# Attention tiles scored two behind the projections, attended four behind in four PSUM banks, and an FFN spread over the tiles of a group

**Profile.** One profiled execution on the slowest core, in us unless ns is written; L12 is line 12 of the kernel. 1 busy time (PEld: TensorE's weight loads), 2 busy tenths in 40 slices (PEclk: granted clock), 3 DMA queues, 4 the chain that ended last, 5 costly groups with the idle time before them and its releaser, 6 DMA issues. The chain is left out here.

```text
span 3429.0 us, 147238 instructions
## 1 busy us (share of the span) xinstructions
PE 3166.3 (92%) x61920; PEld 2480.7 (72%) x61920; DVE 2566.3 (75%) x4192; ACT 2045.1 (60%) x3723; POOL 2352.1 (69%) x2485
## 2 busy tenths in 40 slices
PE   8999799999999998999998999998999999999996
PEld 6777677777777776777776777777777777777774
DVE  6666677777777777777777877777777778777774
ACT  4444466666666665666666665666656666656563
POOL 2222677776777776777777777877777777778772
PEclk9999899999999999999999999999999999999997
DMA  3000000000100000100000000000000000000000
GB/s 109 0 0 0 24 3 3 3 3 3 34 3 3 3 3 3 34 3 3 3 3 3 34 3 3 3 3 9 28 3 3 3 3 9 5 3 3 3 3 26
DMA packets 9189, 33.99 MB, mean 10 GB/s; under 512 B 1311, under 2 KB 3101, under 8 KB 7709
## 3 DMA queue, kind: packets, MB, share of 16 engines
q1 hardware_dynamic: 8172, 24.23, 2.0%
q10 hardware_dynamic: 432, 0.26, 0.0%
HBM read 22.39 MB, written 2.10 MB: 7 GB/s over the span
## 5 line engine op out<-in xcount | busy, mean ns | idle before, releaser
L1067 POOL TENSOR_TENSOR rcos<-rcos,rsin 128x512 f32<-128x512 f32 x768 | 958.6, 1276 | 84.9 <-DVE rsin L1135 84.5
L1072 POOL TENSOR_TENSOR rcos<-rcos,rn 128x1024 f32<-128x1024 f32 x384 | 730.8, 1903 | 15.0
L892 ACT ACTIVATE sq<-psum 128x512 f32<-128x512 f32 x768 | 459.0, 602 | 342.8 <-PE psum L713 312.4
L711 PE MATMUL psum<-wqkv_hi,xs_hi 128*128 128x512 f32 x1152 | 513.5, 446 | 47.3 <-DVE x L1204 18.7
L1135 DVE TENSOR_TENSOR rcos<-psum,tab 128x512 f32<-128x512 f32 x768 | 520.5, 678 | 35.8 <-ACT sq L892 29.9
L1135 DVE TENSOR_TENSOR rsin<-psum,tab 128x512 f32<-128x512 f32 x768 | 521.6, 679 | 0.0
L726 PE MATMUL psum<-ident_sb,rcos 128*128 128x128 f32 x3072 | 449.8, 280 | 62.7 <-POOL rcos L1072 62.7
L726 PEld LDWEIGHTS psum<-ident_sb,rcos 128*128 128x128 f32 x3072 | 351.1, 142 | 171.9 <-POOL rcos L1072 125.2
L783 PE MATMUL psum<-oT,wout_sb 128*128 128x128 f32 x3072 | 422.0, 287 | 48.3 <-issue 46.9
L713 PE MATMUL psum<-wqkv_hi,xs_lo 128*128 128x512 f32 x1152 | 460.5, 400 | 0.0
L712 PE MATMUL psum<-wqkv_lo,xs_hi 128*128 128x512 f32 x1152 | 457.6, 397 | 0.0
(11 more groups left out here) (118 smaller groups left out, 5280.6 us busy)
## 6 DMA issues: line engine op xcount, KB each, us to landing
wqkv_sb<-wqkv_dram SPq DMA_DIRECT2D x6, 1536.0 KB, 6.2
wout_sb<-wout_dram SPq DMA_DIRECT2D x6, 512.0 KB, 3.8
out_dram<-xin SPq DMA_DIRECT2D x8, 256.0 KB, 2.0
w_sb<-w_dram SPq DMA_DIRECT2D x6, 341.0 KB, 6.4
xin<-xT_in_dram SPq DMA_DIRECT2D x1, 1792.0 KB, 9.2
w_raw<-wi_dram SPq DMA_DIRECT2D x5, 256.0 KB, 2.7
w_raw<-wo_dram SPq DMA_DIRECT2D x5, 256.0 KB, 3.0
w_sb<-w_dram SPq DMA_DIRECT2D x6, 128.0 KB
```

The lines of the kernel that those rows point to most:

```text
L711: nc.tensor.matmul(psum[:, b, :], xs_hi[:, j % 2, :], wqkv_hi[:, w], start=True, stop=False)
L892: nc.scalar.activation(sq[:, c, :], psum[:, b, :], ACT.Square).then_inc(sq_done, 1)
L1067: last = nc.gpsimd.tensor_tensor(c[:, :, own], c[:, :, own], s[:, :, other], ALU.add)
L1072: return nc.gpsimd.tensor_tensor(t, t, rn[:, j % 2, HEADS * qk:HEADS * (qk + 1)].unsqueeze(2).to_broadcast([P, HEADS, HD]), ALU.mult)
```

**Old kernel.**

| | before |
|---|---|
| median of 3 runs | 3408.55 us (3399.73 to 3410.08) |
| the profiled execution's own time | 3430.78 us |
| its span in the profile | 3429.0 us |
| PE busy (TensorE, products) | 3166.3 us, 92% |
| PEld busy (TensorE, weight loads) | 2480.7 us, 72% |
| DVE busy (VectorE) | 2566.3 us, 75% |
| POOL busy (GpSimd) | 2352.1 us, 69% |
| ACT busy (ScalarE) | 2045.1 us, 60% |
| mean granted TensorE clock | 0.979 of full speed |

**Task.**

```python
def _dense(x, wi_, wo_):
    return jax.nn.relu(x @ wi_) @ wo_
# mixture: x is [128, 32, 128]
s0 = _dense(x, swi[0], swo[0]); s1 = _dense(x, swi[1], swo[1])
h = jax.nn.relu(jnp.einsum('bsd,bdf->bsf', x, wi[type_label]))
eo = jnp.einsum('bsf,bfd->bsd', h, wo[type_label])
w = softmax(relu(concat([eo[:, 0], s0[:, 0], s1[:, 0]]) @ g1) @ g2)
y = eo * w0 + s0 * w1 + s1 * w2
# then six layers on y; 16 heads of 64, one window of 32 tokens is a whole sample
def attn_layer(x, Wqkv, qs, ksc, Wo):
    q, k, v = jnp.split(x @ Wqkv, 3, -1)          # [.., 1024] each, split into heads
    q = l2norm(q) * qs; k = l2norm(k) * ksc
    q = q * cos * scale + rotate_half(q) * sin * scale
    k = k * cos * inv + rotate_half(k) * sin * inv
    out = local_attention(q, k, v)                # causal softmax(8 q k^T) v in the window
    return out @ Wo
def ffn_layer(x, g, bln, W1, b1, W2, b2):
    xn = (x - mu) / jnp.sqrt(var + 1e-05) * g + bln
    a, gate = jnp.split(xn @ W1 + b1, 2, -1)      # 341 each
    return a * jax.nn.gelu(gate, approximate=False) @ W2 + b2
for i in range(6):
    y = attn_layer(shift_tokens(y), ...) + y
    y = ffn_layer(shift_tokens(y), ...) + y
return x + y
```

**Change tried.** Transposes and scores of a tile come two tiles behind its projections instead of one, and they and attend are placed between the projections. Softmax's sums, division and transpose come three tiles behind, and attend and the output projection four behind. Attend walks the heads in two halves, and gives each of the four samples, 32 rows of the array, a PSUM bank of its own: the two of the scores and two of the ring of four. The ring gets two more uses in each tile. The mean and the variance of a group move to tile 0 of a turn, the normalization to tiles 1 and 2, three up products to tile 2 and three to tile 3 with the down product, and the FFN is one turn further behind. Three turns are unrolled ahead of the loop and two behind it, where one and one were. pT gets a second buffer. ScalarE takes norms and results in a new order, and GpSimd refines and multiplies the norms of a tile one tile later.

```diff
+START = 3
+QK_LAG, P_LAG, AT_LAG = 2, 3, 4
...
+def runs(it, j, lag):
+
+    return not isinstance(it, int) or 0 <= it * GT + j - lag < TURNS * GT
...
 def a_ring_keys():
     keys = []
     for j in range(GT):
-        keys += [("qkv", j, c) for c in range(6)]
+        keys += [("qkv", j, 0), ("qkv", j, 1), ("att", j, 0), ("att", j, 1), ("qkv", j, 2), ("qkv", j, 4), ("qkv", j, 5), ("qkv", j, 3)]
+        if j == 2:
+            keys += [("up", j, c) for c in range(3)]
         if j == 3:
-
-            keys += [None, None] + [("up", j, c) for c in range(6)] + [None, None, ("down", j, 0), None]
+            keys += [("up", j, c) for c in range(3, 6)]
+        if j == 3:
+            keys += [("down", j, 0), None]
     return keys
...
         keys += [("qkT", j, 0), ("qkT", j, 1)]
-        if j == 2:
+        if j == 0:
             keys += [("mean", j, 0)]
         keys += [("qkT", j, 2), ("qkT", j, 3)]
-        if j == 2:
+        if j == 0:
             keys += [("var", j, 0)]
         keys += [("wo", j, 0)]
...
-        pT = sbuf(ctx, "pT", [P, HEADS, SEQ])
+        pT = sbuf(ctx, "pT", [P, 2, HEADS, SEQ])
...
+                    if c == 5 and runs(it, j, AT_LAG):
+                        pe.wait_ge(oT_high_done, n - AT_LAG + 1)
...
                 def transpose_qk(it, j, f):
-                    m = it * GT + j - 1
-                    if f == 0:
-                        pe.wait_ge(q_ready, m + 1)
-                    if f == 2:
-                        pe.wait_ge(k_ready, m + 1)
+                    m = it * GT + j - QK_LAG
+                    pe.wait_ge((q_ready, k_ready)[f // 2], m + 1)
...
                 def score(it, j):
-                    m = it * GT + j - 1
+                    m = it * GT + j - QK_LAG
+                    pe.wait_ge(const_loaded, 80)
                     pe.wait_ge(s_done, known(m))
-                    pe.wait_ge(oT_done, known(m))
+                    pe.wait_ge(oT_done, known(m + 1 + QK_LAG - AT_LAG))
...
-                def attend(it, j, f):
-
-                    m = it * GT + j - 2
-                    if f == 0:
-                        pe.wait_ge(pT_done, known(m + 1))
-                        pe.wait_ge(s_done, known(m + 1))
-                        pe.wait_ge(const_loaded, 80)
-                    else:
-                        pe.wait_ge(av_full, known(m * 4 + 2))
-
-                    for hp in range(HP):
+                def attend(it, j, half):
+
+                    m = it * GT + j - AT_LAG
+
+
+                    if half == 0:
+                        pe.wait_ge(pT_done, m + 1)
+                        done = m + AT_LAG - QK_LAG
+                        pe.wait_ge(s_done, min(done, TURNS * GT) if isinstance(done, int) else done)
                         for o in range(2):
-                            t = slice(SEQ * (2 * f + o), SEQ * (2 * f + o + 1))
+                            key = ("att", j, o)
+                            pe.wait_ge(a_free[a_ring.bank(key)], a_ring.nth(key, it))
+                    a0 = a_ring.bank(("att", j, 0))
+                    for hp in range(4 * half, 4 * half + 4):
+                        for b in range(TB):
+                            t = slice(SEQ * b, SEQ * (b + 1))
                             for odd in range(2):
                                 hh = 2 * hp + odd
-                                at = f * HP * SEQ + SEQ * hp
                                 last = nc.tensor.matmul(
-                                    psum[64 * odd:64 * odd + 64, S0 + o, at:at + SEQ],
-                                    v_sb[t, (j - 2) % 4, hh * HD:(hh + 1) * HD], pT[t, HP * odd + hp, :],
+                                    psum[64 * odd:64 * odd + 64, (S0, S0 + 1, a0, a0 + 1)[b], SEQ * hp:SEQ * (hp + 1)],
+                                    v_sb[t, j, hh * HD:(hh + 1) * HD], pT[t, j % 2, HP * odd + hp, :],
                                     start=True, stop=True)
                             if hp == HP - 1:
                                 last.then_inc(av_full, 1)
...
                 def project_out(it, j):
-                    if j in (0, 2):
-                        pe.wait_ge(wout_loaded, known((((it * GT + j - 2) >> 5) + 1) * 16))
+                    if j == 0:
+                        pe.wait_ge(wout_loaded, (((it * GT - AT_LAG) >> 5) + 1) * 16)
                     b = x_ring.bank(("wo", j, 0))
                     pe.wait_ge(x_free[b], x_ring.nth(("wo", j, 0), it) - 1)
-                    pe.wait_ge(oT_done, known(it * GT + j - 1))
+                    pe.wait_ge(oT_done, it * GT + j - AT_LAG + 1)
+                    pe.wait_ge(oT_high_done, it * GT + j - AT_LAG + 1)
...
                 def turn(it):
-                    front = has_front(it)
                     for j in range(GT):
-                        cd, ef = has_cd(it, j), has_ef(it, j)
-                        mid, last = j == 2 and has_ffn(it), j == 3 and has_ffn(it)
-                        if front:
-                            for c in range(4):
-                                project(it, j, c)
-                        if cd:
+                        if runs(it, j, 0):
+                            project(it, j, 0)
+                        if runs(it, j, QK_LAG):
                             transpose_qk(it, j, 0)
+                        if runs(it, j, 0):
+                            project(it, j, 1)
+                        if runs(it, j, AT_LAG):
+                            attend(it, j, 0)
+                        if runs(it, j, QK_LAG):
                             transpose_qk(it, j, 1)
-                        if front:
+                        if runs(it, j, AT_LAG):
+                            attend(it, j, 1)
+                        if runs(it, j, 0):
+                            project(it, j, 2)
+                        if j == 0 and has_ffn(it):
+                            mean_x(it)
+                        if runs(it, j, QK_LAG):
+                            transpose_qk(it, j, 2)
+                        if runs(it, j, 0):
                             project(it, j, 4)
-                        if mid:
-                            mean_x(it)
-                        if cd:
-                            transpose_qk(it, j, 2)
-                        if ef:
-                            attend(it, j, 0)
-                        if cd:
+                            project(it, j, 5)
+                        if runs(it, j, QK_LAG):
                             transpose_qk(it, j, 3)
-                        if ef:
-                            attend(it, j, 1)
-                        if front:
-                            project(it, j, 5)
-                        if mid:
+                        if runs(it, j, 0):
+                            project(it, j, 3)
+                        if j == 2 and has_ffn(it):
+                            ffn_up(it, j, 0)
+                        if j == 0 and has_ffn(it):
                             mean_square(it)
-                        if last:
-                            ffn_up(it, j)
-                        if cd:
+                        if runs(it, j, QK_LAG):
                             score(it, j)
-                        if ef:
+                        if j == 3 and has_ffn(it):
+                            ffn_up(it, j, 1)
+                        if runs(it, j, AT_LAG):
                             project_out(it, j)
-                        if last:
+                        if j == 3 and has_ffn(it):
                             ffn_down(it, j)
...
-                def take_oT(it, j):
-                    m = it * GT + j - 2
-                    act.wait_ge(av_full, known(m * 4 + 4))
-                    nc.scalar.copy(oT[:, :, :].rearrange("p h (f o t) -> p o f h t", o=2, t=SEQ),
-                                   psum[:, S0:S0 + 2, :].rearrange("p o (f h t) -> p o f h t", f=2, t=SEQ)
-                                   ).then_inc(oT_done, 1)
+                def take_oT(it, j, f):
+                    m = it * GT + j - AT_LAG
+                    act.wait_ge(av_full, m * 4 + 4)
+                    bank = (S0, a_ring.bank(("att", j, 0)))[f]
+                    nc.scalar.copy(oT[:, :, 64 * f:64 * f + 64].rearrange("p h (o t) -> p o h t", t=SEQ),
+                                   psum[:, bank:bank + 2, 0:HP * SEQ].rearrange("p o (h t) -> p o h t", t=SEQ)
+                                   ).then_inc((oT_done, oT_high_done)[f], 1)
...
                 def transpose_p(it, j):
-                    m = it * GT + j - 2
+                    m = it * GT + j - P_LAG
                     dve.wait_ge(pn_done, known(m + 1))
-                    dve.wait_ge(av_full, known(m * 4))
-                    nc.vector.transpose(pT[:, :, :], p_sb[:, :, :]).then_inc(pT_done, 1)
+                    dve.wait_ge(av_full, known((m - 1) * 4))
+                    nc.vector.transpose(pT[:, (j - P_LAG) % 2, :, :], p_sb[:, :, :]).then_inc(pT_done, 1)
                 def rotary(it, j, c):
```

(112 more changed lines are left out.)

263 lines of the change are left out of this document (115 added, 148 removed).

**Forecast.** TensorE's in-order queue was taken as the bound: 15.7 us a tile less 0.3 and 1.0, with 0.3 to 0.4 given back and about 10 us of filling, net some 205 us, so 3,205 us, from 3,110 to 3,320.

**Effect.** Faster: a run takes 4.9% less time than it did.

| | before | after |
|---|---|---|
| median | 3405.49 us (4 runs, 3399.73 to 3410.08) | 3240.1 us (4 runs, 3238.13 to 3246.05) |
| ratio | | 0.9513, 95% interval 0.9485 to 0.9541 |
| the profiled execution's own time | 3430.78 us | 3238.13 us |
| its span | 3429.0 us | 3236.4 us |
| mean granted TensorE clock | 0.979 | 0.988 |

The change makes the kernel 4.9% faster, 165 us by the medians. The profiled execution of before, 3430.78 us, lies above its four runs, so the two spans lie 193 us apart; on the samples of the chip that ran the experiments the kernel before took 3,421 to 3,450 us.

What follows compares the result with a forecast made beforehand.

Steps and rivals of the forecast that it cites:

- the 10 us of filling: Start and end of the pipeline: two more tiles of lag cost about 10 us of filling and draining.
- The size of attend's gain: Attend's small products: at score's pace 2.26 us become 1.3 us, 1.0 us a tile, 185 us over 192 tiles.
- The transposes' wait for GpSimd: TensorE ahead of the transposes: 62.7 us idle go, 0.3 us a tile, with part of 47.3 us before the projections.
- What is given back: Ring of four banks, also carrying attend's results: new waits for free banks give back 0.3 to 0.4 us a tile.
- The spread of the FFN: FFN's up products: spreading moves work and removes some of VectorE's wait for the last ones; no size given.
- VectorE as the next limit: VectorE, busy 75% of the span, about 11.8 us of a tile, becomes nearly as long as TensorE.
- The strongest way to the other side: Attend: small weight loads keep its pace; ring waits exceed the transposes' wait by 0.4 us a tile; about 3,440 us; slower 0.05.

Runs made afterwards that it cites:

- the joined attend: The changed kernel, but both halves of attend follow each other after the second transpose, where a transpose stood between them: 3332.72 us, ratio 0.9704.

**Why the prediction was right, and which of its terms were not.**

The forecast was 3,205 us with a range of 3,110 to 3,320; the kernel took 3,240.1 us against 3,405.49, a ratio of 0.9513. Direction and range were right. It forecast a gain of 205 us and got 165, and several of its terms were off. They cancel in part: a tile gained 0.57 us in attend where 1.0 was forecast, 0.69 us in waits where 0.3 was, and gave back 0.52 us where 0.3 to 0.4 was, which leaves 0.89 us with the small rows. That the time came inside the range owes something to luck. The sum was also off by itself: 0.3 and 1.0 us less 0.3 to 0.4 make 0.9 to 1.0 us and not the 1.0 to 1.1 stated, which over 192 tiles, less the 10 us of filling, is some 3,225 to 3,245 us. No run measured the 10 us apart.

**The main cause is attend's pace, and the new order of stages that lets it use four banks.** With attend's order alone put back in the changed kernel (two samples, two groups of rows at once, in each half) the time rose from a ratio of 0.9513 to 0.9767, which is 87 us of the 165 (92 us over 44 turns of the traces); half of attend went from 0.86 back to 1.13 us. Its records show how: with two groups of rows four records start within 20 ns and then 38 ns pass, four in 59 ns; with four groups eight records start in the same 58 ns. The Trainium skill, TensorE: Matmul & The Clock Gate, section The mechanism (Part 3), says that a weight load overlaps products under way only where the group of rows differs; the trace agrees, in that a round over the groups takes 58 to 59 ns whether there are two of them or four. That pace holds for the first 32 records of a half alone. Soon behind them comes a step of 59 ns, and then records start 6 to 17 ns apart, the last 30 in 0.31 us, as score's do from its 35th record on (two every 17 ns). So in both the second part goes by another limit than the groups of rows, and a half takes 0.79 us. The banks in use at once changed together with the groups of rows, and no run tells the two apart. But the same attend alone in the kernel before made it 5.0% slower (ratio 1.0504), because TensorE waited 150 us for VectorE to free the two banks and the clock fell to 0.941. So attend's part was a gain only in the new order, as far as this was tried.

**The size of attend's gain was too large: 185 us forecast, 87 us when it is undone.** The step that failed set score's 128 records in 1.29 us as the aim for attend's two halves, and its start, 2.26 us, added up durations that overlap what follows by 0.07 us each. Attend went from 2.15 to 1.58 us a tile, 0.57 and not 1.0. Each half is a block of its own and takes 0.79 us from start to next start; both in one block take 1.42 us, so some 0.16 us is the price of the second block. The rest of the miss is that even in one block attend takes 1.42 us where score takes 1.22, counted the same way.

**The transposes' wait for GpSimd is gone, as forecast** (62.7 to 1.2 us idle). By the starts of TensorE's instructions that wait was worth more than the idle time that the page gives, some 91 us, because a busy PE hides part of it. The step from a projection to the mask's product (the product that adds the causal mask ahead of the scores) shrank too, from 1.03 to 0.60 us in the median, 45 us in all, which the forecast had left out, so that this term was sized too small: 0.69 us a tile in place of 0.3. That is the other part of the gain. Taken alone it was none: with the wait taken away in the kernel before (transposes of other data) the time rose by 2.4%, since TensorE then stood still in the scores, 98.8 us in all, and the clock fell to 0.948. But those pauses end 1.37 us behind a packet of code, and the edit had also shortened TensorE's code, so this run doesn't price the wait. A lag of one with all else of the change was not tried, so how much the lag brings by itself stays open.

**What is given back was sized too small and named wrongly.** The forecast was 0.3 to 0.4 us a tile for free banks, and the up and down products took 0.52 us a tile more. Waits that end with a free bank are a small part of it: TensorE's weight loads stand idle for ScalarE's copy of v ahead of the second up product for 41.2 us, and did so for 20.2 us before, 0.11 us a tile more. The larger part is pauses that no semaphore ends, 95 us over 44 turns before and 186 after, 0.52 us a tile more. They end 1.4 us behind the landing of a packet of instructions, they stand whole multiples of 256 instructions apart in TensorE's program, and 24 small instructions ahead of the loop and eight in it moved each of them by 24 places. So TensorE waits there for its own code, though the profile itself only says "issue". What moving them is worth is less sure: the kernel with those instructions was 1.0% faster by its ratio (0.9416), 0.2% by the medians and 0.7% over 44 turns of the traces.

**The spread of the FFN was said to help a little, and it costs 65 to 90 us as it stands.** VectorE's wait for the last up products fell as said, from 127.9 to 38.8 us, but with all six up products in tile 3 again the ratio was 0.925, and 44 turns took 67 us less. The pauses without a semaphore fall by 80 us there (186 to 106), and a turn fetches one packet of code less. The likeliest reading is that the edit moved where the code's packets end, and not that the FFN's place matters as such. That isn't shown: a spread FFN with other packet ends, beyond the eight added instructions, was not tried.

**VectorE as the next limit** was half right: its share in the layers rose from 77% (2,284.3 of 2,960 us) to 83% (2,277.5 of 2,760 us), and it does not set the pace yet, since it waits 265.9 us for squares and transposes and since the kernel with 80 us less of pauses on TensorE was 67 us faster over the same 44 turns.

The strongest way to the other side, that each small weight load sets attend's pace, did not come true. But its other half, that TensorE stops for free banks, is what happened when the four banks were tried without the new order.

**What to carry to other kernels.**

Small products on a few rows gain when they are spread over all four groups of rows, but each group wants a PSUM bank of its own: first find where in the order those banks are free, and only then take them. In a loop body of thousands of TensorE instructions, look for pauses marked "issue" that sit between instructions without a wait; count the instructions between them: if they stand multiples of one number apart, and a few harmless instructions ahead of the loop move them, they are the code's, and the same work in another order may be worth 2 to 3%. A wait that is taken away from the busiest engine is a gain only if the next thing behind it is ready, the code included.

**What the runs showed of the hardware that was not expected.**

- The pauses behind packets of code are 1.0 to 2.3 us long and come two to four times a turn, at places 256 instructions or a multiple of it apart. The longest, but for the jump, stood inside blocks of small products back to back: some 2.0 us inside the joined attend, up to 2.6 us inside the scores of the kernel before without the transposes' wait.
- With four groups of rows the first 32 records of a block of attend start eight in 58 ns; behind them two records take 17 ns, in attend as in score. More groups of rows help only as far as that.
- The jump back to the loop's start took 1.06 us from the last weight load to the next instruction in the kernel before, 1.92 in the changed one, and 1.13 to 1.24 with eight more instructions. The Trainium skill, Advanced Engine Details and Errata, section Control Flow Timing, has about 51 ns for a branch and 108 for one that compares. The time of a jump is ten times that and more in these traces, and the measurement decides here; part of it is the last products themselves, and it ends 1.46 us (median) behind a packet of code.
- The clock falls behind some long pauses of TensorE, whatever ends them. Pauses of over 1.8 us from 420 us on, and those with a stretch at 1.2 GHz that begins in them or within 4.5 us behind them, are 52 of 56 in the kernel before with attend in four banks and 32 of 84 with the joined attend, but 8 of 49 in the changed kernel, 41 of which are the jump. The changed kernel has 55 us of such stretches, the kernel before 123 us, and that one with four banks 409 us. This is one reason why kernels with pauses of the same sum can differ in time.
